# Attention denominators: GpSimd adds the two key blocks of a chunk before TensorE sums them, and ScalarE scales the output rows

### What does this kernel compute?

```python
# layer 0: h = relu(layernorm(x));  x = x + L0(h);  B=8, N=2048, H=4, CHUNK=256, Nc=8
scores = einsum('bhnd,bhjcd->bhnjc', q, kc) / sqrt(Dh)
scores = clip(scores, -10, 10)
scores = where(mask == 0, -10, scores)
attn = softmax(scores, axis=-1)              # within each chunk of 256 keys
ctx = einsum('bhnjc,bhjcd->bhnd', attn, vc)  # summed over the chunks
out = ctx @ Wo.T + bo + h
out = (out - mu) * rsqrt(var + EPS) * gamma + beta
# layer 1 (the second graph layer) follows and is not changed
```

### What does the change do?

GpSimd adds the two exponential blocks of each group into one of three buffers e_sum, so that the denominators need one matmul for each head instead of two. They move to odd groups, one group later than before. In GpSimd's list the context additions of a group come first, then the new addition, then the passes over the output rows; ten mask strips of the first batch are converted between groups. The output rows' subtract-and-scale becomes a scale-and-bias on ScalarE, for which VectorE makes the bias -mean * rs.

```diff
+        e_sum = sb("e_sum", [P, SUMS, 2, TW])          # SUMS = 3
...
+            def sum_blocks(b, g):                      # GpSimd
+                n = b * GROUPS + g
+                pool.wait_ge(exp_done, KPC * (n + 1))
+                if n >= SUMS:
+                    pool.wait_ge(sums_done, (n - SUMS) // PAIRS + 1)
+                pool.tensor_tensor(e_sum[:, n % SUMS], e_sb[:, KPC * n % ES], e_sb[:, (KPC * n + 1) % ES], ALU.add)\
+                    .then_inc(esum_done, 1)
...
-            for m in range((T - 1) * STRIPS):
+            for m in range((T - 1) * STRIPS - LATE):
                 convert_strip(m)
...
                                 add_to_ctx(bb, half * GPH + i)
+                    if 1 <= k <= GROUPS:
+                        sum_blocks(b, k - 1)
+                        if b == 0 and k <= LATE:
+                            convert_strip((T - 1) * STRIPS - LATE + k - 1)
+                    for bb, kk in alive(b, k):
                         affine(bb, kk)
...
+                for i in range(2):                     # ScalarE, YN_AT = (19, 21); before (20, 21) on VectorE
+                    t = tile_at(k, YN_AT[i])
+                    if t is not None:
+                        n = b * T + t
+                        act.wait_ge(stats2_done, n + 1)
+                        for j in (2 * i, 2 * i + 1):
+                            ins = act.activation(hy[:, n % 2, j, :], hy[:, n % 2, j, :], ACT.Identity,
+                                                 bias=nmr2[:, j:j + 1], scale=rs2[:, j:j + 1])
...
                 if n >= ES:                            # VectorE, clip
                     dve.wait_ge(num_done, (n - ES) // KPC + 1)
-                    dve.wait_ge(sums_done, (n - ES) // SPC + 1)
+                    dve.wait_ge(esum_done, (n - ES) // KPC + 1)
...
                 t = tile_at(k, AGGR2_AT)               # VectorE, norm_output
                 if t is not None:
+                    if b or t:
+                        dve.wait_ge(yn_done, b * T + t)
...
-                            ins = dve.tensor_scalar(hy[:, n % 2, j, :], hy[:, n % 2, j, :], mv2[:, j, 0:1],
-                                                    rs2[:, j:j + 1], ALU.subtract, ALU.mult)
+                        if part == 3:
+                            dve.scalar_tensor_tensor(out=nmr2[:, :], in0=mv2[:, :, 0], scalar=-1.0, in1=rs2[:, :],
+                                                     op0=ALU.mult, op1=ALU.mult).then_inc(stats2_done, 1)
...
-                for kb in range(KPC):                  # TensorE, denominators
-                    for hd in range(H):
-                        ins = pe.matmul(psD[32 * hd:32 * hd + 32, :], hot[:, c, :],
-                                        e_sb[:, (SPC * n + KPC * (hd // 2) + kb) % ES, hd % 2, :],
-                                        start=c == 0 and kb == 0, stop=c == CPH - 1 and kb == KPC - 1,
-                                        skip_group_check=True)
+                pe.wait_ge(esum_done, PAIRS * (n + 1))
+                for hd in range(H):
+                    ins = pe.matmul(psD[32 * hd:32 * hd + 32, :], hot[:, c, :],
+                                    e_sum[:, (PAIRS * n + hd // 2) % SUMS, hd % 2, :], start=c == 0, stop=c == CPH - 1,
+                                    skip_group_check=True)
...
-                    if k % 2 == 0 and 2 <= k <= GROUPS:
-                        denominators(b, (k - 2) // 2)
+                    if k % 2 and 3 <= k < GROUPS + 2:
+                        denominators(b, (k - 3) // 2)
```

More of the change, by code:

```diff
@@ L51 @@
 ES = 8
+SUMS = 3
 NS = 13
@@ L67 @@
 OUT_AT, STAT2_AT, AGGR2_AT, RSQRT2_AT = 11, 12, 14, (15, 15, 16, 17)
-YN_AT, AFFINE_AT = 20, 28
+YN_AT, AFFINE_AT = (19, 21), 28
 TAILG = GROUPS + AFFINE_AT + 2
@@ L150, in layer0 @@
         mv2 = sb("mv2", [P, TB, 2])
-        rs2 = sb("rs2", [P, TB])
+        rs2, nmr2 = sb("rs2", [P, TB]), sb("nmr2", [P, TB])
         tmp2 = sb("tmp2", [P, TB])
@@ L184, in layer0 @@
         numcopy_done = sem("numcopy_done")
+        esum_done = sem("esum_done")
         sums_done = sem("sums_done")
@@ L197, in layer0 @@
         y_done = sem("y_done")
+        stats2_done = sem("stats2_done")
         yn_done = sem("yn_done")
@@ L479, in follow @@
                     ins.then_inc(hr_done, 1)
+                for i in range(2):
[6 more added lines that the diff above has]
+                                                 bias=nmr2[:, j:j + 1], scale=rs2[:, j:j + 1])
+                        if i:
+                            ins.then_inc(yn_done, 1)
             for v in range(-STEPS, GAP):
@@ L642, in norm_output @@
                         ln_rsqrt(dve, link2, part, rs2[:, :], tmp2[:, :], var2[:, :], mv2)
[L643 to L647, removed]
-                            ins = dve.tensor_scalar(hy[:, n % 2, j, :], hy[:, n % 2, j, :], mv2[:, j, 0:1],
-                                                    rs2[:, j:j + 1], ALU.subtract, ALU.mult)
-                        if i:
-                            ins.then_inc(yn_done, 1)
+                        if part == 3:
+                            dve.scalar_tensor_tensor(out=nmr2[:, :], in0=mv2[:, :, 0], scalar=-1.0, in1=rs2[:, :],
+                                                     op0=ALU.mult, op1=ALU.mult).then_inc(stats2_done, 1)
             for v in range(-STEPS, GAP):
```

### What did one profiled run look like?

One profiled execution on the slowest core, in us unless ns is written; L12 is line 12 of the kernel. 1 busy time (PEld: TensorE's weight loads), 2 busy tenths in 40 slices (PEclk: granted clock), 3 DMA queues, 4 the chain that ended last, 5 costly groups with the idle time before them and its releaser, 6 DMA issues. The chain is left out here.

```text
span 4817.9 us, 86405 instructions
## 1 busy us (share of the span) xinstructions
PE 4575.7 (95%) x35848; PEld 2664.0 (55%) x35848; DVE 3709.2 (77%) x5119; ACT 2922.5 (61%) x3370; POOL 1975.9 (41%) x1414
## 2 busy tenths in 40 slices
PE   7999999999999999999999999849999999999998
PEld 3334334333333433433433433239999999999998
DVE  5786786777677678678678667758989889889896
ACT  4554554555455355355455455438888878888785
POOL 3232232223232133223223222425767657566685
PEclk9999999999999999999999999969999999999999
DMA  5001000000000000000100000011212212022111
GB/s 197 1 10 36 10 10 27 19 10 26 13 11 23 18 10 18 27 10 10 36 10 10 10 18 10 14 51 34 76 35 67 62 42 75 31 67 69 35 58 45
DMA packets 126984, 161.02 MB, mean 33 GB/s; under 512 B 8832, under 2 KB 109184, under 8 KB 126592
## 3 DMA queue, kind: packets, MB, share of 16 engines
q1 hardware_dynamic: 126592, 155.49, 10.1%
HBM read 121.64 MB, written 33.83 MB: 32 GB/s over the span
## 5 line engine op out<-in xcount | busy, mean ns | idle before, releaser
L503 ACT ACTIVATE e_sb<-e_sb 128x1024 f32<-128x1024 f32 x1024 | 1082.6, 1057 | 1115.5 <-DVE e_sb L603 1078.5
L603 DVE SCALAR_TENSOR_TENSOR e_sb<-psS,mask 128x1024 f32<-128x1024 f32 x1024 | 1203.8, 1217 | 435.6 <-PE psS L744 434.4
L1335 PE MATMUL psA<-xy,ring_p 128*128 128x195 bf16 x8192 | 1399.3, 248 | 19.6 <-DVE red L1215 19.6
L1335 PE MATMUL psA<-xy,ring_s 128*128 128x195 bf16 x8192 | 1399.0, 248 | 0.0
L1135 ACT ACTIVATE ring_s<-eiB,ejb 128x1024 int8<-128x1024 f32 x1024 | 1088.5, 1135 | 8.8 <-PE psA L1335 8.8
L744 PE MATMUL psS<-qT,kT 64*128 64x512 f32 x4096 | 1042.5, 613 | 3.0 <-DVE e_sb L603 3.0
L757 PE MATMUL psN<-e_sb,v_sb 128*32 128x512 f32 x8192 | 992.6, 602 | 0.0
L391 POOL TENSOR_TENSOR ctxT<-ctxT,num 128x512 f32<-128x512 f32 x384 | 490.5, 1278 | 1130.4 <-DVE num L582 857.7
L1335 PEld LDWEIGHTS psA<-xy,ring_p 128*128 128x128 fp8e4 x8192 | 799.5, 98 | 24.9 <-DVE red L1215 22.6
L1335 PEld LDWEIGHTS psA<-xy,ring_s 128*128 128x128 fp8e4 x8192 | 798.6, 97 | 8.0 <-issue 0.2
L744 PEld LDWEIGHTS psS<-qT,kT 64*128 64x128 f32 x4096 | 407.0, 186 | 519.8 <-issue 390.7
(11 more groups left out here) (106 smaller groups left out, 4052.4 us busy)
## 6 DMA issues: line engine op xcount, KB each, us to landing
eiB<-ei_between SPq DMA_DIRECT2D x64, 512.0 KB, 4.1
xin<-x SPq DMA_DIRECT2D x32, 512.0 KB, 3.8
xr<-x SPq DMA_DIRECT2D x32, 512.0 KB, 4.8
x_between<-hy SPq DMA_DIRECT2D x32, 512.0 KB, 3.1
xin<-x_between SPq DMA_DIRECT2D x32, 512.0 KB, 5.5
xo<-x_between SPq DMA_DIRECT2D x32, 512.0 KB, 4.4
out<-o_sb SPq DMA_DIRECT2D x32, 512.0 KB, 5.3
xr<-adjT SPq DMA_DIRECT2D x24, 512.0 KB, 4.3
```

The source lines that it names most:

```text
L503: act.activation(e_sb[:, n % ES], e_sb[:, n % ES], ACT.Exp, scale=SCALE).then_inc(exp_done, 1)
L603: dve.scalar_tensor_tensor(out=e_sb[:, n % ES], in0=psS[:, s % 2], scalar=-CLIP_RAW, in1=mask[:, kb, cols][:, None, :].to_broadcast([P, 2, ...
L1335: ins = pe.matmul(psA[:, i % BANKS, br * PARTS * XW:(br + 1) * PARTS * XW], part[:, n % RING, k, tt * TW + j * P:tt * TW + (j + 1) * P], x ...
```

### How fast was the old version?

| | before |
|---|---|
| median of three runs | 4822.62 us |
| profiled execution | 4819.66 us |
| its span | 4817.9 us |
| mean granted TensorE clock | 0.984 |
| TensorE busy | 4575.7 us (95%) |
| VectorE busy | 3709.2 us (77%) |
| ScalarE busy | 2922.5 us (61%) |
| GpSimd busy | 1975.9 us (41%) |

### Faster or slower?

Run time went down by 1.5%.

The kernel after takes 4750.81 us, the median of four runs (4749.52 to 4752.78), beside 4823.02 us before on the same chips: a ratio of 0.9852, 95% interval 0.9835 to 0.9869, or 72 us less. The forecast was 4,650 us, in a range from 4,590 to 4,735; the time lies above the range.

The account below looks back on a forecast made before the run. TensorE was taken to set the pace in the first layer, about 3,260 of 4,818 us. 4,823 - 234 (denominators) + 65 (VectorE waits) gave about 4,650 us; range 4,590 to 4,735 in 8 of 10 cases.

Parts of the forecast that it names:

- Halving the denominators: In the first layer, GpSimd adding two key blocks halves sixteen TensorE records per chunk: 0.915 us, 256 chunks, 234 us saved.
- floor of 4,588 us: Kernel time if the whole 234 us saved on TensorE's path came through, the most the change can bring.
- the cost put on VectorE: VectorE's longer waits for GpSimd, in groups with clips, normalizations and reciprocals: 2 us per tile, 32 tiles, about 65 us.
- the tiny steps of the inverse root: VectorE's tensor-by-tensor step, 161 ns at best, median 1,257 ns, waits out one GpSimd addition; waits get more and longer.
- no gain on the output rows' subtract-and-scale: The step leaves VectorE and costs ScalarE about 0.6 us a block, 75 us in all, in idle time.
- It keeps up, with little room: GpSimd, with the new additions, needs about 4.1 us per group against a new TensorE period near 4.5 us.
- 90% for GpSimd: GpSimd's predicted busy share with the additions, in pieces of 2.37 us, making VectorE's waits more and longer.
- strongest way to end slower: GpSimd delays VectorE 2.4 us in nearly every group and falls behind; 0.6 us more per group than saved, about 4,890 us.

### Why was the prediction wrong?

The direction was right, and so was the kind of cost: small VectorE steps that wait until a GpSimd instruction ends. Halving the denominators was said to free 0.915 us of TensorE per chunk, 234 us, down to a floor of 4,588 us. It freed 0.86 us per chunk by the trace, 220 us. With halved denominators and no additions on GpSimd the kernel took 4592.93 us; of these 230 us, 12 come from the subtract-and-scale on ScalarE (4810.75 us alone) and 218 from the denominators. So the gain on TensorE was there to be had. That the floor was met within 5 us is in part luck: 14 us too many for the denominators and the 12 us left out nearly cancel. And it was no floor, as the kernel with both inverse roots on GpSimd went below it (4575.58 us).

The step that failed is the cost put on VectorE: "I estimate 2 us lost per tile of 512 rows, 32 tiles, about 65 us". Measured, 4750.81 - 4588 = 163 us were lost, 5.1 us per tile. The main cause is the inverse root of the output rows' variance, eleven steps on 128x4 numbers per tile: with GpSimd's additions but without these steps the kernel took 4591.12 us, 160 us less. The same root left out of the kernel before gave 34 us (4786.75 us), so about 126 us of the 160 came with the change. The forecast saw that the tiny steps of the inverse root wait for GpSimd's instructions, and that the additions would be longer ones. What it did not count is that the root is a chain of dependent steps. In the kernel before, one of three waited, for a single context addition of 1.26 us, after which GpSimd was idle and the next step ran in 0.16 us. After the change GpSimd starts the addition of exponentials right behind the context addition, so the step behind can wait again, for 2.3 us. The three steps that one round of the root takes went from 1.15 us on average (127.9 us for 111 rounds) to 2.55 us (298.2 us for 117), while TensorE's groups became shorter and hid less: the additions cost 158 us beside halved denominators (4750.81 against 4592.93) and 122 us beside whole ones (4932.66 against 4810.75). TensorE's idle time in most of the first layer (150 to 3080 us) rose from 62 to 187 us, nearly all of it in waits for VectorE. 23 us of it were waits for one other VectorE step with its tensors in SBUF, which makes the inverse denominators r_s; its mean rose from 940 to 1316 ns.

That this is the cause, and not VectorE's sheer work or a late GpSimd, is shown from three sides. Taking the root's steps away gave 160 us back, though they are only 1.8 us of work per tile. Doing them on GpSimd, the engine forecast to be short of room, gave 143 us back. And with GpSimd making the additions but TensorE's work left as before, the kernel went to 4932.66 us, 110 us slower than before, and neither TensorE nor VectorE waited there for the sums. Cutting each addition into two instructions of 1.29 us gave 31 us back although GpSimd was busy 73 us longer: the length of GpSimd's instructions matters.

The forecast put no gain on the output rows' subtract-and-scale beyond room on VectorE. That was wrong too: with it back on VectorE, the change took 4853.87 us, slower than before, so that part is worth 103 us beside the additions, and only 12 us alone (4810.75 us). These steps wait for GpSimd like the root's. The gain of 72 us is what two opposed effects leave: the 220 us that TensorE saves on the denominators and the gain from the scale's move, less what VectorE's remaining steps wait.

"It keeps up, with little room", said of GpSimd, held: TensorE waited 6.4 us in all for the sums. Its 90% for GpSimd counts the groups alone; from 1500 to 2500 us, with the work between them, GpSimd was busy 673 us of 1000. The forecast's strongest way to end slower, delays of VectorE in nearly every group, did not come: TensorE waited 110 times for the VectorE steps behind such delays and for the clips, in some 490 groups. The sum given for that way does not follow from its words: 4,890 us is 0.6 us lost in each of 512 groups against 0.46 us saved, while 0.6 us more than saved would give about 5,130 us.

A part of the loss is TensorE's clock. Behind the wait of 2.00 us the next numerators took 3.59 us instead of 1.92. The view by stretches of the kernel after, with the granted clock in the third column from the right:

```profile
1726.00:1730.00 4.00, 2.00 (x10) 1.04 (x6) 3.86 (x6) 0.60 (x1) 2.79 (x3) 1.00 0.00 0
1730.00:1734.00 4.00, 4.00 (x19) 0.85 (x20) 3.94 (x5) 2.23 (x3) 2.41 (x3) 0.57 0.00 0
1734.00:1738.00 4.00, 4.00 (x29) 1.30 (x31) 3.96 (x3) 2.86 (x6) 2.27 (x1) 1.00 0.00 0
```

The mean of 0.57 is the lower level, 1.2 GHz, for most of these four microseconds, after TensorE had been idle half of the four before. From 150 to 2800 us the mean granted clock was 1.00 before, 0.98 after, and 1.00 again with both roots on GpSimd. For the same 33,800 matmul records TensorE was busy 4402.4 us after the change and 4347.5 us with halved denominators and no additions. So of the 157 us between the spans of these two, 55 are TensorE working longer and 102 are idle time. No run held the clock and changed the waits alone, so how much of the 55 us is the clock stays open; it came and went with the waits.

### What carries over to other kernels?

Before giving GpSimd more work, list VectorE's instructions that have two tensors in SBUF, or a tensor by scalar step from SBUF to SBUF, and look where their durations end: if they end with GpSimd's, each will last as long as the GpSimd instruction it meets. Count a chain of dependent tiny steps once for every GpSimd instruction that can follow behind, not once for the chain, and price it in the groups where VectorE has no slack. Such a chain can be moved to GpSimd itself: here that took 4750.81 us to 4607.69 us with the output rows' root, and to 4575.58 us with the input rows' root as well. Leave a chain like this out of the kernel before, too: here that showed that 34 of the 160 us were not the change's.

### What did the runs show of the hardware that was not expected?

- A VectorE instruction with one tensor in PSUM, or a reciprocal on one SBUF tensor, was not seen to wait for GpSimd: 979 clips between 1159 and 1227 ns and 248 reciprocals between 892 and 949 ns, with GpSimd busy two thirds of the time.
- GpSimd does a step on 128x4 in 0.19 to 0.23 us, with starts 0.28 us apart in a dependent chain, where VectorE's undisturbed steps take 0.16 us and start 0.19 us apart. For 128x1024 it takes 2.4 us.
- TensorE ran at its lower clock after a wait of 2.00 us for VectorE (granted 0.57 over the next four microseconds), though it had been busy throughout the four microseconds before 1726 us.
